# Four wide attentions: where a token tile's scores, norm and turn stand in each engine's order

### Which function is being tuned?

```python
def _cross_attention(q_in, kv_in, wq, bq, wk, bk, wv, bv, wo, bo, bias_k, bias_v):
    qh = (q_in @ wq + bq).reshape(b, q_len, H, K)          # q_in = layer norm of x
    kh = (kv_in @ wk + bk).reshape(b, t, H, K)
    vh = (kv_in @ wv + bv).reshape(b, t, H, K)
    kh = jnp.concatenate([kh, jnp.broadcast_to(bias_k, (b, 1, H, K))], axis=1)
    vh = jnp.concatenate([vh, jnp.broadcast_to(bias_v, (b, 1, H, K))], axis=1)
    logits = jnp.einsum('bqhk,bthk->bhqt', qh, kh) / scale
    weights = jax.nn.softmax(logits, axis=-1)
    ctx = jnp.einsum('bhqt,bthk->bqhk', weights, vh).reshape(b, q_len, H * K)
    return ctx @ wo + bo
# layer: x = x + attention1(norm(x)); x = x + attention2(norm(x)); x = x + mlp(norm(x))
```

### What was edited?

- Scores of even tiles stay in banks 0 and 1, those of odd tiles go to banks 2 and 5; TensorE issues the scores of tile i+1 after turning the probabilities of tile i-1 and ahead of the output of tile i-1. A tile's scores now wait for VectorE's reading of the tile two before.
- Norm and turn of tiles 0 and 1 stand in the building phase (the statistics, z, and first weights go into a helper `first_tiles`, called at the end of the phase before); tile i's z stands two tiles ahead and its statistics three.
- The copy of the turned probabilities on ScalarE stands behind both halves of the next tile's exponentials instead of between them.
- At the end of an even attention one of the next building phase's head products stands ahead of each of the last two outputs; at the end of an odd one, half of the MLP's first `up` stands in either place, in banks 0, 1 and 2, 5, and `turn_m` uses bank 7.

The diff (left out: the same edit of GpSimd's list for attentions 2 and 3):

```diff
@@ -321,13 +321,14 @@
 
         def up_slot(l, b, f):
 
-            if l == 2 and b == 0:
-                bank, half = ((2, 4, 5, 6)[f // 2], f % 2)
+            if b == 0 and l > 0:
+                bank, half = (((2, 4, 5, 6) if l == 2 else (0, 1, 2, 5))[f // 2], f % 2)
             else:
                 bank, half = f // 2, f % 2
             return ps[:, bank, half * 256:(half + 1) * 256]
 
-        TURN_M = ((7, 7), (5, 5), (4, 2), (5, 5))
+        TURN_M = ((7, 7), (7, 7), (4, 2), (7, 7))
+        SCORES = ((0, 1), (2, 5))
 
         def turn_bank(l, b):
 
@@ -506,8 +507,8 @@
             def tokens(a):
                 for n in range(TILES):
                     k = n % 2
-                    if n + 2 < TILES:
-                        power(f"T{a}", n + 2, 1)
+                    if n + 3 < TILES:
+                        power(f"T{a}", n + 3, 1)
                     if n == 0:
                         pool.wait_ge(crow_ready, a + 1)
                     pool.wait_ge(z_ready, SEQ[a] * TILES + n + 1)
@@ -548,12 +549,14 @@
 
             pool.wait_ge(xb_ready, TILES)
             mlp_rows(0, "L0_mlp_b2")
+            first_norms(0)
             keys(0, range(2))
-            first_norms(0)
+            power("T0", 2, 1)
             keys(0, range(2, H))
             tokens(0)
+            first_norms(1)
             keys(1, range(2))
-            first_norms(1)
+            power("T1", 2, 1)
             keys(1, range(2, H))
             tokens(1)
             mlp_rows(1, "L1_b_fc2")
...
@@ -825,14 +830,15 @@
                               start=(d == 0), stop=(d == 1))
                 last.then_inc(kv_ps, 1)
 
-            def turn_z(tile, n, bank=7):
-
-                k = tile % 2
+            def turn_z(tile, n):
+
+                k, at = tile % 2, 256 if tile == 1 else 0
                 pe.wait_ge(z_ready, n + 1)
-                if n >= 1:
+                if n >= 1 and tile != 1:
                     pe.wait_ge(h_ready, n)
                 for d in range(DH):
-                    last = nc.tensor.transpose(ps[:, bank, d * P:(d + 1) * P], z[:, k, 0, d * P:(d + 1) * P], ident[:, :])
+                    last = nc.tensor.transpose(ps[:, 7, at + d * P:at + (d + 1) * P],
+                                               z[:, k, 0, d * P:(d + 1) * P], ident[:, :])
                 last.then_inc(zT_ps, 1)
 
             def keys(a, seq):
@@ -868,7 +874,8 @@
                         heads_kv(a, h + 1)
                     products(h)
                     if h == 0:
-                        turn_z(0, seq * TILES, bank=6)
+                        turn_z(0, seq * TILES)
+                        turn_z(1, seq * TILES + 1)
 
             def tokens(a, seq):
 
@@ -878,21 +885,23 @@
                 def constant_row():
 
                     pe.wait_ge(vacc_ready, H * (a + 1))
-                    pe.wait_ge(vw_act, H * (a + 1))
-                    pe.wait_ge(vw_dve, H * (a + 1))
                     mm(ps[:, 6, 0:D], ones[:, :], vacc[:, :], start=True, stop=False)
                     mm(ps[:, 6, 0:D], ones[0:1, :], bo[:, a, :], start=False, stop=True).then_inc(crow_ps, 1)
 
                 def scores(g):
                     n, k, b = base + g, g % 2, g // 2
                     pe.wait_ge(h_ready, n + 1)
-                    if g >= 1:
-                        pe.wait_ge(s_used, n)
+                    if g == 1:
+
+                        pe.wait_ge(vw_act, H * (a + 1))
+                        pe.wait_ge(vw_dve, H * (a + 1))
+                    elif g >= 2:
+                        pe.wait_ge(s_used, n - 1)
                     sl = slice(2 * (b % 2), 2 * (b % 2) + 2)
                     for half in range(2):
                         cols_of = slice(4 * half, 4 * half + 4)
                         for d in range(DH):
-                            last = mm(ps[:, half, :], hT[:, k, d, 0:P],
+                            last = mm(ps[:, SCORES[k][half], :], hT[:, k, d, 0:P],
                                       A[:, d, b // 2, cols_of, sl, :].rearrange("p r s k -> p r (s k)"),
                                       start=(d == 0), stop=(d == 1))
                         last.then_inc(s_half if half == 0 else s_ps, 1)
@@ -919,33 +928,36 @@
                         last = mm(ps[:, 6, 0:D], pT[:, k, c, :], VW[:, b, c, :], start=(c == 0), stop=(c == PAIRS - 1))
                     last.then_inc(o_ps, 1)
 
-                for i in range(TILES):
-                    scores(i)
-                    if i == 0:
-                        constant_row()
+                scores(0)
+                constant_row()
+                turn_z(2, base + 2)
+                scores(1)
+                for i in range(1, TILES + 1):
+                    if i < TILES or a % 2 == 1:
+                        turn_p(i - 1)
+                    if i + 2 < TILES:
+                        turn_z(i + 2, base + i + 2)
+                    if i + 1 < TILES:
+                        if a % 2 == 1 and i == TILES - 2:
+                            pe.wait_ge(h_ready, base + TILES)
+                            turn_m(a, 0)
+                        scores(i + 1)
+                    elif a % 2 == 1:
+                        if i == TILES - 1:
+                            turn_m(a, 1)
+                            pe.wait_ge(s_used, base + TILES - 1)
+                            up(a, 0, range(0, 4))
+                        else:
+                            pe.wait_ge(s_used, base + TILES)
+                            up(a, 0, range(4, FT))
                     else:
-                        turn_p(i - 1)
-                    if i + 1 < TILES:
-                        turn_z(i + 1, base + i + 1)
-                    if a % 2 == 1 and i == TILES - 2:
-                        turn_m(a, 0)
-                    if i >= 2:
-                        output(i - 2)
-                if a % 2 == 1:
-                    pe.wait_ge(s_used, base + TILES)
-                    up(a, 0, range(0, 4))
-                    turn_m(a, 1)
-                output(TILES - 2)
-                if a % 2 == 0:
-                    pe.wait_ge(s_used, base + TILES)
-                    heads_kv(a + 1, 0)
-                    heads_kv(a + 1, 1)
-                else:
-                    up(a, 0, range(4, 6))
-                turn_p(TILES - 1)
-                output(TILES - 1)
-                if a % 2 == 1:
-                    up(a, 0, range(6, FT))
+                        if i == TILES - 1:
+                            pe.wait_ge(s_used, base + TILES - 1)
+                            heads_kv(a + 1, 0)
+                        else:
+                            turn_p(TILES - 1)
+                            heads_kv(a + 1, 1)
+                    output(i - 1)
 
             def attend2(seq):
                 base = seq * TILES
@@ -1240,10 +1252,11 @@
                 if i >= 11 and i % 8 == 3:
                     values0(i // 8 - 1)
 
-            def plus_one(n, bank=7):
-
-                act.wait_ge(zT_ps, n + 1)
-                a_(hT[:, n % 2, :, 0:P], ps[:, bank, 0:D].rearrange("p (d n) -> p d n", d=DH), ACT.Identity,
+            def plus_one(n):
+
+                at = 256 if n % TILES == 1 else 0
+                act.wait_ge(zT_ps, n + (2 if n % TILES == 0 else 1))
+                a_(hT[:, n % 2, :, 0:P], ps[:, 7, at:at + D].rearrange("p (d n) -> p d n", d=DH), ACT.Identity,
                    bias=ones[:, 0:1]).then_inc(h_ready, 1)
 
             def scaled(n, scale, offset, bank=7):
@@ -1292,7 +1305,8 @@
                         a_(VW[C:P, 1 - h % 2:B:2, h // 2, :], ps[C:P, 4 + k, :].rearrange("p (g n) -> p g n", g=2),
                            ACT.Copy).then_inc(vw_act, 1)
                     if step == 1:
-                        plus_one(seq * TILES, bank=6)
+                        plus_one(seq * TILES)
+                        plus_one(seq * TILES + 1)
 
             def tokens(a, seq):
                 base = seq * TILES
@@ -1310,22 +1324,21 @@
                     n, k = base + g, g % 2
                     act.wait_ge(sub_half, 8 * a + g + 1)
                     a_(prob[:, k, 0:HALF], prob[:, k, 0:HALF], ACT.Exp, scale=scale).then_inc(e_half, 1)
-                    if g >= 1:
-                        turned_p(g - 1)
                     act.wait_ge(s_used, n + 1)
                     a_(prob[:, k, H * C:PN], mx2[:, k, :], ACT.Exp, scale=-scale)
                     a_(prob[:, k, HALF:H * C], prob[:, k, HALF:H * C], ACT.Exp, scale=scale).then_inc(e_ready, 1)
-                    if g + 1 < TILES:
-                        plus_one(base + g + 1)
+                    if g >= 1:
+                        turned_p(g - 1)
+                    if g + 2 < TILES:
+                        plus_one(base + g + 2)
                     if a % 2 == 1 and g == TILES - 2:
                         turned_m(a, 0)
                 if a % 2 == 1:
+                    turned_m(a, 1)
                     gelus(a, 0, range(0, 4))
-                    turned_m(a, 1)
```

(36 more changed lines are left out.)

### What does the profiler show before the change?

How to read it: one execution, slowest core, us unless ns; L and a number is a source line. 1 busy time by engine, 2 the same in 40 slices (tenths; PEclk the granted TensorE clock), 3 DMA queues, 4 the chain that set the end, 5 groups by cost and what they waited for, 6 DMA issues and landing times.

```text
span 1011.9 us, 16254 instructions
## 1 busy us (share of the span) xinstructions
PE 928.4 (92%) x5784; PEld 762.8 (75%) x5784; DVE 616.1 (61%) x1378; ACT 514.7 (51%) x1268; POOL 484.7 (48%) x509
## 2 busy tenths in 40 slices
PE   6999989889998999989899899899998989989798
PEld 4676767789895678956589688799975679856698
DVE  2666768541778857689631466333778847798540
ACT  3666666654664326643455343664663327632662
POOL 2644657365453424545458144084543325455373
PEclk8999999999999999999999999899999999999999
DMA  9100000000362003310000200020460004200000
GB/s 346 41 1 2 2 1 1 1 2 1 125 218 85 1 1 125 126 63 1 1 21 1 84 2 1 3 92 22 151 255 1 1 22 146 84 1 1 1 11 32
DMA packets 15027, 52.49 MB, mean 52 GB/s; under 512 B 1507, under 2 KB 4067, under 8 KB 13796
## 3 DMA queue, kind: packets, MB, share of 16 engines
q1 hardware_dynamic: 14948, 51.46, 14.7%
HBM read 50.41 MB, written 1.05 MB: 51 GB/s over the span
## 4 chain that ended last, share of the span: by engine, by line
PE 73%; DVE 15%; ACT 5%; issue 3%; POOL 2%; DMA 0%; SPq 0%; DVEq 0%; ACTq 0%; POOLq 0%
PE ps L895 7%; PE ps L919 6%; PE ps L822 5%; PE ps L824 5%; PE ps L862 5%; PE ps L851 4%; PE ps L730 4%; PE ps L717 3%; PE ps L649 3%; PE ps L650 3%; PE ps L651 3%; PE ps L692 3%; PE ps L630 3%; PE ps L631 3%; PE ps L632 3%
## 5 line engine op out<-in xcount | busy, mean ns | idle before, releaser
L895 PE MATMUL ps<-arena,hT 128*128 128x512 f32 x256 | 120.1, 613 | 19.8 <-ACT hT L1246 19.8
L919 PE MATMUL ps<-arena,pT_all 128*128 128x256 f32 x512 | 116.4, 380 | 7.3 <-ACT pT_all L1305 5.9
L493 POOL TENSOR_TENSOR arena<-arena,rinv 128x640 f32<-128x640 f32 x64 | 80.4, 1256 | 82.9 <-DVE rinv L1443 82.5
L518 POOL TENSOR_TENSOR prob<-prob,rinv 128x512 f32<-128x512 f32 x32 | 49.5, 1547 | 134.3 <-DVE rinv L1639 134.3
L919 PEld LDWEIGHTS ps<-arena,pT_all 128*128 128x128 f32 x512 | 94.8, 190 | 20.5 <-ACT pT_all L1305 6.8
L485 POOL TENSOR_TENSOR rstd<-var,neg_half 128x1 f32<-128x1 f32 (+1 forms) x56 | 35.4, 633 | 152.0 <-DVE var L1458 152.0
L895 PEld LDWEIGHTS ps<-arena,hT 128*128 128x128 f32 x256 | 48.5, 194 | 73.2 <-issue 48.1
L1312 ACT ACTIVATE prob<-prob 128x512 f32<-128x512 f32 x32 | 20.2, 630 | 162.5 <-DVE prob L1627 162.5
L1198 ACT ACTIVATE arena_r<-ps,cols 128x256 fp32r<-128x256 f32 x128 | 66.4, 519 | 60.2 <-PE ps L632 60.1
L537 POOL TENSOR_TENSOR arena_r<-arena,arena_r 128x512 fp32r<-128x512 f32 x64 | 83.8, 1331 | 13.2 <-ACT arena L1199 13.2
L461 POOL TENSOR_TENSOR vacc<-vacc,vpart 128x256 f32<-128x256 f32 x60 | 44.1, 734 | 89.9 <-ACT vpart L1281 89.6
(11 more groups left out here) (162 smaller groups left out, 2417.2 us busy)
## 6 DMA issues: line engine op xcount, KB each, us to landing
ring<-in_heads_dram SPq DMA_DIRECT2D x64, 512.5 KB, 3.4
w<-in_w_dram SPq DMA_DIRECT2D x8, 1024.0 KB, 7.4
x<-in_x_dram SPq DMA_DIRECT2D x1, 1024.0 KB, 10.2
lnb<-in_lnb_dram SPq DMA_DIRECT2D x4, 256.0 KB, 8.8
ring<-in_wp_dram SPq DMA_DIRECT2D x1, 1024.0 KB, 5.2
out_dram<-x SPq DMA_DIRECT2D x4, 256.0 KB, 2.2
arena<-in_kinT_dram SPq DMA_DIRECT2D x1, 960.0 KB, 7.8
brow<-in_brow_dram SPq DMA_DIRECT2D x1, 768.0 KB, 11.4
```

Of the source, the lines that this page charges most:

```text
L493: g.tensor_tensor(w, w, rinv[:, n % 2, 0:2].unsqueeze(2).broadcast_to([P, 2, KEYS0]), ALU.mult)\
L895: last = mm(ps[:, half, :], hT[:, k, d, 0:P], A[:, d, b // 2, cols_of, sl, :].rearrange("p r s k -> p r (s k)"), start=(d == 0), stop=(d = ...
L919: last = mm(ps[:, 6, 0:D], pT[:, k, c, :], VW[:, b, c, :], start=(c == 0), stop=(c == PAIRS - 1))
```

### How long did it take before?

| stretch before (us of the profiled span) | length | TensorE busy | VectorE busy | GpSimd busy |
|---|---|---|---|---|
| whole profiled execution (its own time 1011.92, span 1011.9) | 1011.9 | 928.4 | 616.1 | 484.7 |
| attention 0, tokens: 303.5 to 383.0 | 79.50 | 74.12 | 58.13 | 25.52 |
| attention 1, tokens: 431.0 to 517.0 | 86.00 | 74.46 | 63.15 | 38.06 |
| attention 2, tokens: 751.0 to 831.0 | 80.00 | 74.62 | 58.50 | 25.54 |
| attention 3, tokens: 878.7 to 965.0 | 86.30 | 74.77 | 63.47 | 38.04 |

### Did it help?

The edit saved 1.7% of the run time.

The kernel went from 1011.26 us (median of 4 runs, 1010.83 to 1011.92) to 995.15 us (median of 4, 994.16 to 998.71): ratio 0.9834, 95% interval 0.9808 to 0.9859. The two profiled executions have spans of 1011.9 and 993.7 us, 18.2 us apart.

What follows compares the result with a forecast made beforehand. TensorE was taken to bound the token phases; 22 to 24 us won from its standstill at heads and tails, less 3 for VectorE's longer list, gave 991 us, 8 times in 10 between 982 and 1002.

Steps and rivals of the forecast that it cites:

- Heads: First tiles of an attention: scores follow scores, so TensorE waits only once more, about 1 us, for the first probabilities.
- Tails of the even attentions: End of attentions 0 and 2: a head product covers each copy of probabilities; 1.6 us of standstill in attention 0.
- Even attentions: Attentions 0 and 2, head and tail together: a gain of 6 to 7 us from each.
- Odd attentions: Attentions 1 and 3: about 5 us gained in each, with TensorE still waiting for the MLP's norm and its split.
- the loop through GpSimd and VectorE: Tail of odd attentions, recurring after 11.9 us: it stays, starts some 3 us earlier, loses about 1 us a round.
- Minus 3 us for VectorE's longer list at the ends of the phases: Ends of the phases before the attentions: 3 us taken off the gain, as the last add comes later there.
- The other side: TensorE's fixed order and VectorE's late add cause some 4 us waits at eight places: 1018 us; slower given 0.07.

### Why was the prediction right and where it was wrong?

The prediction was 991 us, in a range of 982 to 1002, and the kernel took 995.15 us (1011.26 before). Direction and range held; several terms of the sum did not.

**Main cause.** The largest part of the gain is the tails. A product of the next step that was due anyway (a head product of the next building phase, or half of the MLP's first `up`) now runs while ScalarE copies the probabilities. With the tails alone put back to their old order the kernel took 1003.68 us, a ratio to before of 0.9896 against 0.9834, and TensorE stood 1.18 and 1.17 us again before the last two outputs of an even attention. In stages the tails are 7.8 of the 18.2 us between the profiled spans: 2.88 in each even attention, 1.04 in each odd one. The earlier norm and turn of the first tiles give 0.7 to 1.0 us at each of four building phases, 3.4 together, where TensorE had waited 0.87 us for the first tile's norm; no run isolates this part. The clock gives 3.4 in layer 2. The rest of the token phases gives 3.6: 0.5 in each odd attention and 1.27 in each even one, which is less than the 1.71 us that the clock had lost there in the head.

**Heads, forecast: one more wait of about 1 us, for the first probabilities.** This step failed. In an even attention TensorE waited 0.49, 1.48 and 1.24 us, almost as long as the 3.5 us before. The forecast left out VectorE's round from one softmax to the next. In the odd attentions it is 7.85 us a tile with 0.21 us of pause and was 7.89 before, against TensorE's 8; scores that come two tiles ahead cannot hurry an engine without idle time. In the even attentions it was 7.17 us at the third tile and became 8.10, as the norm now runs beside GpSimd's product and takes 1.13 us instead of 0.41. So there the change itself slowed the engine that feeds TensorE; what the heads would gain with the norm elsewhere, no run shows. With all scores in one pair of banks again the kernel took 997.59 us, a ratio to before of 0.9842 against 0.9834: the second pair brings nothing that can be measured.

**Tails of the even attentions, forecast: a head product covers each copy.** Right in mechanism. They are worth 2.88 us in each, more than the 1.6 us of standstill that the forecast counted; behind the new heads the old order of the tail stands 2.35 us, where it stood 1.88 in the kernel before.

**Even attentions, forecast 6 to 7 us each.** They gave 4.15 each, of which 1.71 is the clock that no longer fell in the head. The forecast's own terms give less than it said: 3.5 us in the head less 1 that stays, 1.6 in the tail and 1.7 of clock are 5.8.

**Odd attentions, forecast about 5 us each.** They gave 1.55 each. That the loop through GpSimd and VectorE stays was right. Both numbers for its gain failed: it starts 0.5 us earlier, not 3, because VectorE's pace before it is the same; and its round is 11.87 us against 11.88, not 1 us less. ScalarE's copy of the probabilities had stood between the exponentials, but VectorE's pause for them is 0.21 us in both traces, so nothing hung on it. When only GpSimd's two powers for the MLP's norm were moved ahead of its wait for the softmax and of the splitting of weights, the round fell to 8.90 us, each odd attention lost another 5.5 us, and the kernel took 987.48 us. That shows what held them.

**Minus 3 us for VectorE's longer list at the ends of the phases.** Wrong in sign: those places gained 0.7 to 1.0 us each.

**The clock between attention 1 and attention 2.** Not foreseen: 5.12 us were lost there before and 1.71 after. Without that loss the stretch is 226.5 us before and 225.8 after. The last 0.7 us is the building phase. The granted clock differs between executions of one kernel too: over four executions of the changed kernel its mean was 0.982 to 0.987, and the slowest (998.71 us) had the lowest. So this part of the gain is luck. Over the whole profiled span the clock cost about 17 us before (granted 0.983) and 13 after (0.987); the odd attentions of the changed kernel have a fall each that the kernel before did not have.

**The other side, forecast 1018 us from waits of 4 us at eight places.** By its own terms that is nearer 1020 (32 us against a gain of 22 to 24). Its mechanism was there and smaller: an output waited for the add behind the softmax, 1.24 us in an even attention, 1.01 and 3.44 in an odd one. With the add moved into the softmax these waits were gone and the kernel took 995.78 us. Each even attention was 1.3 us shorter, so the late add had cost that much there. Each odd one was 1.5 to 1.6 us longer: TensorE came to the MLP's first `up` no sooner, and a fall of the clock then lay inside it.

**Luck in the total.** The even attentions gave 8.3 us where 12 to 14 were forecast and the odd ones 3.1 where 10 were. Against that the building phases gave 3.4 where 3 had been taken off, and the clock in layer 2 another 3.4. The forecast came within about 4 us of the measured time because these misses offset each other.

### What carries over to other kernels?

Before one engine is let run ahead, look in the timeline at the engine that feeds it: if that one has no pause in its round, more buffers only move the wait to another line. The same look should ask what an operation will run beside in its new place. A wait that a longest-wait list names (here the add) is not yet a cost: move it and compare stage by stage, as the whole time (995.78 against 995.15 us) hid a gain of 1.3 us in two stages and a loss of 1.5 in two others. Where a loop repeats in the chain that ended last, look there first. Independent products of the next phase are best spent one by one, each in front of an instruction that waits for a copy, and a short operation that another engine needs should stand ahead of its own engine's long waits.

### What did the runs show of the hardware?

**The granted clock moves where the code does not change.** Layer 2's attention has the same instructions in all six traces, but the number of falls to 0.50, which is 1.2 of 2.4 GHz, differs: one to four in the stretch from attention 1 to attention 2. Two windows of the trace in which only the tails were put back to their old order, and one of the changed kernel (length; busy times; then the granted clock):

```profile
609.00:613.00 4.00, 4.00 (x13) 3.10 (x12) 0.00 (x0) 0.00 (x0) 3.84 (x6) 0.57 0.00 0
633.00:641.00 8.00, 7.54 (x35) 7.11 (x36) 2.55 (x7) 3.82 (x9) 0.00 (x0) 0.57 0.01 2
```

```profile
630.00:634.00 4.00, 4.00 (x19) 3.56 (x19) 1.80 (x4) 1.50 (x4) 0.00 (x0) 0.57 0.01 4
```

A fall costs 1.7 us (4.00 times one less 0.57), and 3.4 where two follow each other (8.00 times one less 0.57). One that falls ahead of a wait costs less: in attention 1 of the changed kernel the output at 487.66 us took 5.10 us, but TensorE still waited 1.49 us for the scores to be read afterwards. When VectorE's add was moved into the softmax, the fall came some 8 us later in the stage, behind that wait and inside the first half of the MLP's first `up`, which took 4.4 us instead of 2.9; the odd attention was 1.6 us longer. Why the clock falls at one place and not at another stays open; no run here isolates it.

**VectorE's norm waits for GpSimd.** The change puts the norm of a tile right behind the softmax, where GpSimd multiplies the probabilities. VectorE's timeline of attention 1 after, and then GpSimd's:

```profile
428.08 0.40 DVE L1477 TENSOR_SCALAR z<-x,mv,rstd 128x256 f32<-128x256 f32 x1
...
435.27 1.13 DVE L1477 TENSOR_SCALAR z<-x,mv,rstd 128x256 f32<-128x256 f32 x1
436.32 0.41 DVE L1469 BATCH_NORM_STATS2 stat<-x 128x6 f32<-128x256 f32 x1
```

```profile
434.70 1.55 POOL L519 TENSOR_TENSOR prob<-prob,rinv 128x512 f32<-128x512 f32 x1 [0.95 <-DVE rinv L1659]
```

The same operation takes 0.40 us alone and 1.13 us beside GpSimd's product: it starts 0.57 us into the product and ends at 436.40, 0.15 us after the product's end at 436.25. The Trainium skill, page "SBUF — State Buffer", section "Who interferes with whom", says that a VectorE operation in a two-port mode and a GpSimd operation contend for a shared pair of ports: the one that issues first has the pair for its whole instruction, and the other blocks fully. The trace agrees in that the norm, the later of the two, ends only when the product has ended, 1.13 against 0.40 us; in which mode the norm runs, no row here shows.
